# A dense output projection whose softmax sums travel over DRAM, in a gated cross-attention and experts kernel

## The chip, the cores and the metric

The kernel runs on one core of a Trainium2 chip. The metric is device time in microseconds of one execution, as the median of three runs. TensorE (PE) multiplies matrices, VectorE (DVE), ScalarE (ACT) and GpSimd (POOL) compute on vectors, and SyncE (SP) issues nearly all transfers of this kernel. Each engine works through its own instructions in order and waits on semaphores for the others.

## What is computed

Eight batches of 512 tokens with 256 features go through gated attention of 16 heads (16 features each) over 512 context rows and the causal part of the batch's own rows, an output projection with a bias, and then one of eight experts per token. Cut to the attention:

```
q = layernorm(x) @ Wq;  k, v = split(concat(ctx, layernorm(x)) @ Wkv)
attn = softmax(causal(q @ k.T * 16 ** -0.5))
x = x + tanh(g_xattn) * (concat_heads(attn @ v) @ Wout + bout)
x = x + tanh(g_ffn) * expert_of_token(layernorm(x))
```

The division by the softmax's sum is done after `attn @ v`: the kernel multiplies v by the unnormalised exponentials, has a column of ones beside v that yields the sums, and divides the result.

## The kernel before

Four stages run one after the other. `setup` builds constants and scales the projection weights by tanh of the gate. `project` makes q, k and v of all batches, splits q and k in three bf16 parts and stores them in DRAM. `attend` is the attention loop, with the output projection, the second normalisation and the choice of experts of the batch before woven into it as a "tail". `experts` sorts and computes the experts' work.

In `attend` a batch has four quads `q` of four heads, and a quad 16 steps `u`. At each step TensorE makes scores with the keys on the partitions (`key_scores`, L1004) and, for a quad or two ahead, scores with the queries on the partitions for the maxima (`row_scores`, L985 to L987); at every second step from 5 on it multiplies exponentials and values (`values`, L1016). ScalarE takes the exponentials (L943), VectorE the maxima (L683). Psum buffers are two for row scores and three for key scores, in one ring each with the tail's products. SyncE in each quad loads the stack of q and k for a later quad (12 transfers, L119), the values (L125), in quads 0 and 1 a part of the experts' second weights (L594), and sends the maxima's shift (L570, at step 11), for which TensorE waits at the head of the next quad.

The output of a quad, `psO`, has each head on 32 partitions: 16 of features and 16 that hold sums. The ones are set in another group of four columns for each quad (`SN`), with zeros elsewhere, so the sums of the four quads can be added into one tile without overwriting each other (`gather` on GpSimd, L630). VectorE inverts this tile in four pieces (`sums`, L698) and spreads it with a shuffle (L707) for each quad, at steps 4 to 14 of quad 0 of the next batch, and GpSimd divides (`divide`, L636). `project_out` (L1026) then multiplies four tiles `ot` of 128 partitions, of which half carry no features, with `wout`, that has zeros on those rows; the bias comes in through a row of sums. The tail's places are tables: `TAIL_ROW` (psA products: 0 to 3 are the projections of 128 rows each, 7 the gate scores, 8 the ranks), `TAIL_COL` (psS products: 4 and 5 the transposes, 6 the reduced rows), `TAIL_DVE` for VectorE. Batch 0 has no tail, batches 1 to 7 have that of the batch before, and the tail of batch 7 runs by itself behind the loop, together with the split of the experts' first weights in high and low halves (`load_w1` L401, `high_w1` L407, `low_w1` L413): four loads of 2 MB over two buffers, so load 2 waits for the low half of 0 (VectorE) and load 3 for that of 1 (GpSimd).

In `project`, VectorE first writes selection rows into the key stacks (`select`, L287), GpSimd clears the value tiles and writes the ones (L229, L232); then batch after batch is normalised, transposed and multiplied.

## Time and profile before

| What | us |
|---|---|
| median of 3 runs (1319.96 to 1320.64) | 1320.26 |
| the profiled execution | 1319.6 |
| its span, first to last instruction | 1317.9 |
| setup block | 0 to 8.4 |
| project | 8.7 to 200 |
| attend: maxima ahead of the loop | 202 to 228 |
| attend: loop of 8 batches | 228 to 1017.8 |
| attend: tail of the last batch | 1017.8 to 1074 |
| experts | 1074 to 1318 |

| Engine | busy us | share |
|---|---|---|
| PE | 1184.6 | 90% |
| DVE | 872.5 | 66% |
| ACT | 718.7 | 55% |
| POOL | 296.7 | 23% |

The shares are means over stages with different limits. A busy time counts the union of an engine's instructions; since matmuls are pipelined and their ends modelled, they overlap in the chronological views. A row of a chronological view gives the start from the span's begin, the length, the engine, the line in the program, the operation with output and inputs, how many follow each other, and in brackets how long the engine had been idle and who released it.

### The profile page before, as it was taken

How to read it: one execution, taken by the hardware profiler on the slowest of the kernel's cores; microseconds unless marked ns; L12 is line 12 of the kernel's file. 1: busy time of each engine (PE TensorE's matmuls, PEld its weight loads, DVE VectorE, ACT ScalarE, POOL GpSimd, SP SyncE). 2: the span in 40 equal slices, each digit the busy share in tenths (PEclk: the TensorE clock that was granted, in tenths of full speed). 3: DMA queues.
4: the chain of work that ended last, by engine and by line, in shares of the span. 5: the costliest groups of instructions: out<-in, count | busy, mean ns of one | idle time of the engine just before them, and what ended most of it. 6: DMA issues, size and time to landing. Idle time of an engine off the chain costs nothing. (4 is left out here: it accounts for less than half of the span.)

```text
span 1317.9 us, 29188 instructions
## 1 busy us (share of the span) xinstructions
PE 1184.6 (90%) x9266; PEld 677.4 (51%) x9267; DVE 872.5 (66%) x1493; ACT 718.7 (55%) x1585; POOL 296.7 (23%) x275
## 2 busy tenths in 40 slices
PE   3998987999999999999999999999998429999997
PEld 1655552443544544444534444444442318999997
DVE  7443327778768768768768867867861636666765
ACT  1554550767567567566566566666666514444443
POOL 5433330001202202202202202202202421111111
PEclk9999995999999999999999999999999659999999
DMA  3599951747438437437536635634401646666663
GB/s 128 218 296 261 353 233 53 129 68 125 70 62 142 73 54 123 98 54 120 101 53 109 113 53 105 117 53 96 76 2 57 232 157 229 237 227 230 224 232 112
DMA packets 85381, 180.36 MB, mean 137 GB/s; under 512 B 11534, under 2 KB 52177, under 8 KB 79058
## 3 DMA queue, kind: packets, MB, share of 16 engines
q1 hardware_dynamic: 81874, 171.24, 52.2%
q0 software_dynamic: 3456, 8.46, 1.8%
q8 instruction: 29, 0.48, 0.1%
q14 instruction: 22, 0.18, 0.1%
HBM read 91.36 MB, written 46.35 MB: 104 GB/s over the span
## 5 line engine op out<-in xcount | busy, mean ns | idle before, releaser
L683 DVE TENSOR_REDUCE nm<-psA 128x1 f32<-128x640 f32 (+3 forms) x512 | 510.8, 1017 | 156.5 <-PE psA L987 153.6
L943 ACT ACTIVATE wide<-psS 128x512 f32<-128x512 f32 (+1 forms) x896 | 451.3, 573 | 245.2 <-PE psS L1007 126.4
L1004 PE MATMUL psS<-W 104*128 104x512 bf16 (+3 forms) x1024 | 298.7, 347 | 25.0 <-ACT wide L943 23.8
L1016 PE MATMUL psO<-wide,W 128*32 128x512 f32 (+3 forms) x2048 | 229.3, 532 | 0.0
L1004 PEld LDWEIGHTS psS<-W 104*128 104x128 bf16 x1024 | 92.4, 98 | 241.3 <-ACT wide L943 183.3
L985 PE MATMUL psA<-W 96*128 96x512 bf16 x512 | 201.8, 394 | 12.2 <-PEq L178 7.5
L986 PE MATMUL psA<-W 96*128 96x128 bf16 (+3 forms) x512 | 157.3, 307 | 0.0
L1344 ACT ACTIVATE g<-fH,b1T 128x128 f32<-128x128 f32 x320 | 91.5, 369 | 117.7 <-PE fH L1433 112.3
L1433 PE MATMUL fH<-hh,wide 128*128 128x128 bf16 x1920 | 122.1, 221 | 5.0 <-DVE hh L1370 5.0
L1433 PEld LDWEIGHTS fH<-hh,wide 128*128 128x128 bf16 x1920 | 115.2, 99 | 7.4 <-issue 5.7
L987 PE MATMUL psA<-mask_q,identb 128*128 128x128 bf16 x512 | 115.1, 225 | 0.0
L1444 PE MATMUL fY<-W,gh 128*128 x640 | 111.3, 273 | 0.4
L1007 PE MATMUL psS<-mask_k,identb 128*128 128x128 bf16 x512 | 99.2, 220 | 0.0
L278 DVE SCALAR_TENSOR_TENSOR rest<-psQ,part 128x512 f32<-128x512 f32 x48 | 32.0, 682 | 88.8 <-ACT part L311 82.6
L1444 PE MATMUL fY<-W,gl 128*128 x320 | 87.2, 273 | 0.0
L1324 POOL DMA_INDIRECT out_dram<-res,ids x40 | 39.5, 988 | 204.1 <-DVE res L1394 202.4
L987 PEld LDWEIGHTS psA<-mask_q,identb 128*128 128x128 bf16 x512 | 50.7, 99 | 66.5 <-issue 8.5
L630 POOL TENSOR_TENSOR lsum<-lsum,ot 128x512 f32<-128x512 f32 x16 | 20.2, 1265 | 285.6 <-ACT ot L951 278.9
L242 POOL TENSOR_TENSOR part<-rest,part 128x512 bf16<-128x512 f32 x48 | 55.9, 1168 | 100.9 <-ACT part L318 100.3
L1026 PE MATMUL psA<-wout,ot 128*128 128x256 f32 x256 | 64.8, 400 | 15.1 <-POOL ot L636 11.5
L985 PEld LDWEIGHTS psA<-W 96*128 96x128 bf16 x512 | 50.4, 98 | 45.7 <-DVE nm L683 13.9
L1016 PEld LDWEIGHTS psO<-wide,W 128*32 128x32 f32 x2048 | 43.8, 108 | 50.1 <-issue 32.0
(167 smaller groups left out, 1384.2 us busy)
## 6 DMA issues: line engine op xcount, KB each, us to landing
wide<-W SPq DMA_DIRECT2D x40, 1024.0 KB
W<-qk_parts SPq DMA_DIRECT2D x192, 128.0 KB, 5.2
qk_parts<-part SPq DMA_DIRECT2D x16, 1152.0 KB, 5.4
v_quads<-vs SPq DMA_DIRECT2D x8, 2048.0 KB, 7.6
W<-v_quads SPq DMA_DIRECT2D x32, 512.0 KB, 6.9
W<-qk_parts SPq DMA_DIRECT2D x192, 64.0 KB, 4.6
stage<-in_L_ffn_w_dram SPq DMA_DIRECT2D x16, 512.0 KB, 7.6
wide<-in_L_ffn_w_dram SPq DMA_DIRECT2D x4, 2048.0 KB, 7.8
```

What stands on the lines that cost most here:

```text
L683: dve.tensor_reduce(nm[q % 2][:, i, h:h + 1], ps[:, 0:TM + (i + 1) * P], AX.X, ALU.max, negate=True).then_inc(row_read, 1)
L943: act.activation(pr[g % 2][:, h, 512 * k:512 * k + width(bank)], psS[cols_r.bank(kind, "exp", q, u, k)][:, 0:width(bank)], ACT.Exp).then_i ...
L985: pe.matmul(ps[:, 0:TM], mine, ks[q][0:SROWS, h, 0:TM], start=True, stop=True)
L986: pe.matmul(ps[:, TM:nk], mine, ks[q][0:SROWS, h, TM:nk], start=True, stop=False)
L987: pe.matmul(ps[:, nk - P:nk], c["identb"][:], c["mask_q"][:], start=False, stop=True).then_inc(row_done, 1)
L1004: ins = pe.matmul(ps[:, at:at + nq], ks[q][0:SROWS + MROWS, h, kb * P:(kb + 1) * P], qs[q][0:SROWS + MROWS, h, q0:T], start=True, stop=not ...
L1007: ins = pe.matmul(ps[:, at:at + P], c["identb"][:], c["mask_k"][:], start=False, stop=True)
L1016: ins = pe.matmul(psO[32 * h:32 * h + 32, q0:T], vq[q][:, kb, h, :], pr[g % 2][:, h, at:at + T - q0], start=kb == 0, stop=kb == KB - 1)
L1026: ins = pe.matmul(ps[:, 0:D], ot[q][:, n * P:(n + 1) * P], c["wout"][:, q, :], start=q == 0, stop=q == QUADS - 1)
L1344: ins = act.activation(g[r % 2][:, f, :], psH[2 * (r % 2) + j][:, k, :], ACT.Gelu, bias=b1T[:, bass.ds(e * FC + f, 1)])
L1433: ins = pe.matmul(psH[2 * p + j][:, k, :], own[p][:, kc, a, f * P:(f + 1) * P], hh[p][:, kc, b, :], start=n == 1, stop=n == 3 * KC)
L1444: ins = pe.matmul(psY[p][:, 0:D], (gl if b else gh)[p][:, f, :], W2[:, bass.ds(at + (f * 2 + a) * D, D)], start=f == 0 and m == 0, stop=f ...
```

## The change

Three things change.

The output of a quad is repacked by SyncE (`repack`): for each of its four heads one transfer moves the 16 feature rows to their place in one of two dense tiles `pk`, and one writes a row of sums to DRAM (`sums_d`). All columns beside v are ones now, so one memset replaces the zeros and ones. `collect` reads the sums of a batch back as 128x64, VectorE inverts them in one instruction (`inverse_sums`, at step 12 of quad 0), `spread` writes the inverse to DRAM, waits for that, and reads it back in 16 transfers, each broadcasting one head's row to its 16 partitions. GpSimd adds the bias to the residual rows and divides two tiles instead of four. `project_out` has two matmuls instead of four. `gather`, the shuffles and `osb`, `lsum` are gone.

The tail moves: projections from steps 2, 4, 6, 8 of quad 1 to 4, 6, 8, 10, ScalarE's normalisation from steps 2 and 3 of quad 2 to 4 and 5, transposes, reduced rows, gate scores and ranks one step back.

In `project`, the loads of the first two batches and of the weights are issued by SyncE within the setup block, the first memset of the values too, and `select` is called at the ends of the first two batches.

```diff
-SN = DH // QUADS
+CH = 8
+PK = 16 * 2 * HQ
...
+        def load(sp, b, p):
+            sp.dma_start(xc[p][:, 0:NB, :], ctx[bass.ds(b, 1)].rearrange("a (n p) d -> p (a n) d", p=P)).then_inc(x_in[p], 16)
+            sp.dma_start(xc[p][:, NB:KB, :], x[bass.ds(b, 1)].rearrange("a (n p) d -> p (a n) d", p=P)).then_inc(x_in[p], 16)
+
+        def first_loads(sp):
+            load(sp, 0, 0)
+            sp.dma_start(wq_s[:], wq.rearrange("(c p) n -> p c n", p=P)).then_inc(w_in, 16)
+            sp.dma_start(wkv_s[:], wkv.rearrange("(c p) n -> p c n", p=P)).then_inc(w_in, 16)
+            load(sp, 1, 1)
+
+        def fill(pool, p):
+            pool.memset(vs[p][:], 1.0).then_inc(ones_set, 1)
+
+        before(first_loads, lambda pool: fill(pool, 0))
...
-                load(0, 0)
-                sp.dma_start(wq_s[:], wq.rearrange("(c p) n -> p c n", p=P)).then_inc(w_in, 16)
-                sp.dma_start(wkv_s[:], wkv.rearrange("(c p) n -> p c n", p=P)).then_inc(w_in, 16)
-                load(1, 1)
...
-                for p in range(2):
-                    pool.memset(vs[p][:], 0.0).then_inc(ones_set, 1)
-                    pool.wait_ge(ones_set, (1 + QUADS) * p + 1)
-                    for q in range(QUADS):
-                        pool.memset(vs[p][:, q, :, :, DH + SN * q:DH + SN * (q + 1)], 1.0).then_inc(ones_set, 1)
-                        pool.wait_ge(ones_set, (1 + QUADS) * p + q + 2)
-                    if p == 0:
-                        rstd(0)
+                rstd(0)
+                fill(pool, 1)
...
+                    if isinstance(i, int) and i == 0:
+                        select(2 * p)
+                        select(2 * p + 1)
...
-                select(0)
-                select(1)
                 moments(0, 0)
                 normalise(0, 0)
-                select(2)
-                select(3)
...
-        osb = sb("osb", [P, T], F32)
-        lsum = sb("lsum", [P, T], F32)
-        ot = [sb(f"ot{q}", [P, T], F32) for q in range(QUADS)]
+        raw = [sb(f"raw{p}", [P, T], F32) for p in range(2)]
+        pk = [sb(f"pk{k}", [P, T], F32) for k in range(KC)]
+        ot = [sb(f"ot{k}", [P, T], F32) for k in range(KC)]
+        lc = sb("lc", [P, T // CH], F32)
+        li = sb("li", [P, T // CH], F32)
...
-        TAIL_ROW = {(1, 2): 0, (1, 4): 1, (1, 6): 2, (1, 8): 3, (2, 13): 7, (3, 5): 8}
-        TAIL_COL = {(2, 6): 4, (2, 8): 5, (2, 10): 6}
+        TAIL_ROW = {(1, 4): 0, (1, 6): 1, (1, 8): 2, (1, 10): 3, (2, 14): 7, (3, 6): 8}
+        TAIL_COL = {(2, 7): 4, (2, 9): 5, (2, 11): 6}
...
+                def repack(n, q):
+                    sp.wait_ge(o_out, n + 1)
+                    for h in range(HQ):
+                        o, r = 64 * (q % 2) + DH * h, raw[q % 2]
+                        sp.dma_start(pk[q // 2][o:o + DH, :], r[32 * h:32 * h + DH, :]).then_inc(pk_in[q % 2], 16)
+                        sp.dma_start(sums_d[HQ * q + h:HQ * q + h + 1, :], r[32 * h + DH:32 * h + DH + 1, :]).then_inc(pk_in[q % 2], 16)
+
+                def collect(tb):
+                    for p in range(2):
+                        sp.wait_ge(pk_in[p], 2 * PK * (tb + 1))
+                    sp.dma_start(lc[:], sums_d.rearrange("h (c n) -> (h c) n", c=CH)).then_inc(l_in, 16)
+
+                def spread(tb):
+                    sp.wait_ge(l_inv, tb + 1)
+                    sp.dma_start(inv_d.rearrange("h (c n) -> (h c) n", c=CH), li[:]).then_inc(l_st, 16)
+                    sp.wait_ge(l_st, 16 * (tb + 1))
+                    for k in range(KC):
+                        for h in range(P // DH):
+                            o = P // DH * k + h
+                            sp.dma_start(hT[DH * h:DH * (h + 1), k, :], inv_d[o:o + 1, :].to_broadcast([DH, T])).then_inc(r_in, 16)
...
+                        if q == 1 and not first:
+                            sp.wait_ge(ot_done, KC * b)
+                        if not (first and q == 0):
+                            repack(n - 1, (q - 1) % QUADS)
+                        if q == 0 and not first:
+                            collect(b - 1)
...
+                        if q == 0 and not first:
+                            spread(b - 1)
...
+                repack(B * QUADS - 1, QUADS - 1)
+                collect(B - 1)
                 for w in range(4):
                     if w >= 2:
                         sp.wait_ge(w1_lo[w - 2], 1)
                     load_w1(sp, c, w1, w, w1_in)
+                    if w == 0:
+                        spread(B - 1)
...
-                def gather(b, q):
-
-                    pool.wait_ge(o_out, QUADS * b + q + 1)
-                    if q > 1:
-                        pool.wait_ge(l_out, (QUADS - 1) * b + q - 1)
-                    pool.tensor_tensor(lsum[:], osb[:] if q == 1 else lsum[:], raw[q][:], ALU.add).then_inc(l_out, 1)
-
                 def divide(tb):
 
-                    for q in range(QUADS):
-                        pool.wait_ge(r_out, QUADS * tb + q + 1)
-                        pool.tensor_tensor(ot[q][:], raw[q][:], hT[:, q % 2, :], ALU.mult).then_inc(ot_done, 1)
+                    pool.wait_ge(x_in, 16 * (tb + 1))
+                    pool.tensor_tensor(xres[:], xres[:], c["boutb"][:].unsqueeze(1).to_broadcast([P, NB, D]), ALU.add).then_inc(xb_done, 1)
+                    pool.wait_ge(r_in, 16 * (P // DH) * KC * (tb + 1))
+                    for k in range(KC):
+                        pool.tensor_tensor(ot[k][:], pk[k][:], hT[:, k, :], ALU.mult).then_inc(ot_done, 1)
...
-                        if q >= 2:
-                            gather(b, q - 1)
                         if q == 0 and not first:
-                            gather(b - 1, QUADS - 1)
...
-                def sums(tb, part):
-
-                    if part < 4:
-                        dve.wait_ge(l_out, (QUADS - 1) * (tb + 1))
-                        piece = lsum[:, part * P:(part + 1) * P]
-                        ins = dve.reciprocal(piece, piece)
-                        if part == 3:
-                            ins.then_inc(l_inv, 1)
-                    else:
-                        q = part - 4
-                        dve.wait_ge(l_inv, tb + 1)
-                        if q >= 2:
-                            dve.wait_ge(ot_done, QUADS * tb + q - 1)
-                        dve.sem_inc(passed_dve, 1)
-                        dve.stream_shuffle(hT[:, q % 2, :], lsum[:],
-                                           [DH + SN * q + k % SN for k in range(32)]).then_inc(r_out, 1)
-
+                def inverse_sums(tb):
+
+                    dve.wait_ge(l_in, 16 * (tb + 1))
+                    dve.reciprocal(li[:], lc[:]).then_inc(l_inv, 1)
...
-                            dve.wait_ge(x_in, 16 * tb + 16)
+                            dve.wait_ge(xb_done, tb + 1)
...
-                TAIL_DVE = ((1, 2), (1, 4), (1, 6), (1, 8), (1, 9), (1, 9), (1, 10), (1, 11), (1, 12), (1, 13), (1, 15), (2, 13),
-                            (2, 14), (2, 15), (3, 0), (3, 1), (3, 2), (3, 3), (3, 4), (3, 5), (3, 6), (3, 7))
-                SUMS = {4: 0, 5: 1, 7: 2, 8: 3, 10: 4, 11: 5, 13: 6, 14: 7}
+                TAIL_DVE = ((1, 4), (1, 6), (1, 8), (1, 10), (1, 11), (1, 11), (1, 12), (1, 13), (1, 14), (1, 15), (2, 1), (2, 14),
+                            (2, 15), (3, 0), (3, 1), (3, 2), (3, 3), (3, 4), (3, 5), (3, 6), (3, 7), (3, 8))
...
-                            if q == 0 and u in SUMS and not first:
-                                sums(b - 1, SUMS[u])
+                            if (q, u) == (0, 12) and not first:
+                                inverse_sums(b - 1)
...
-                                    if q == 1 and not first:
-                                        act.wait_ge(ot_done, QUADS * b)
-                                    if q >= 2 and not first:
-                                        act.wait_ge(row_done, rows_r.count(b, kind, "tail", 3))
-                                    act.activation(raw[(q - 1) % QUADS][:], psO[:], ACT.Copy).then_inc(o_out, 1)
+                                    if q == 3 or not first:
+                                        act.wait_ge(pk_in[(q - 1) % 2], PK * (2 * b + (1 if q == 3 else 0 if q > 0 else -1)))
+                                    act.activation(raw[(q - 1) % 2][:], psO[:], ACT.Copy).then_inc(o_out, 1)
...
-                                    if (q, u) in ((2, 2), (2, 3)):
-                                        normal(b - 1, u - 2)
+                                    if (q, u) in ((2, 4), (2, 5)):
+                                        normal(b - 1, u - 4)
...
-                    pe.wait_ge(ot_done, QUADS * tb + QUADS)
+                    pe.wait_ge(ot_done, KC * tb + KC)
                     wait(pe, row_read, rows_r.reused(b, kind, name, n))
                     ps = psA[rows_r.bank(kind, name, n)]
-                    for q in range(QUADS):
-                        ins = pe.matmul(ps[:, 0:D], ot[q][:, n * P:(n + 1) * P], c["wout"][:, q, :], start=q == 0, stop=q == QUADS - 1)
+                    for k in range(KC):
+                        ins = pe.matmul(ps[:, 0:D], ot[k][:, n * P:(n + 1) * P], c["wout"][:, k, :], start=k == 0, stop=k == KC - 1)
...
-                sp.wait_ge(cleared, 1)
-                for h in range(HQ):
-                    sp.dma_start(c["wout"][32 * h:32 * h + DH, :, :],
-                                 wout.rearrange("(q h d) n -> h d q n", q=QUADS, h=HQ)[h]).then_inc(wload, 16)
-
-                sp.dma_start(c["wout"][DH:DH + 1, 0, :], bout.rearrange("(a n) -> a n", a=1)).then_inc(wload, 16)
-                sp.wait_ge(wload, 16 * (HQ + 1))
+                sp.dma_start(c["wout"][:], wout.rearrange("(k p) n -> p k n", p=P)).then_inc(wload, 16)
+                sp.dma_start(c["boutb"][:], bout.rearrange("(a n) -> a n", a=1).to_broadcast([P, D])).then_inc(wload, 16)
+                first_loads(sp)
...
+                fill(pool)
```

TensorE in the loop, quad 1, before: from the row scores of step 2 (`psA<-W`) over the projection (`psA<-wout,ot`) to the key scores of step 3 (`psS<-W`).

```order
727 L985 MATMUL psA<-W 128x512
728 L986 MATMUL psA<-W 128x384
729 L987 MATMUL psA<-mask_q,identb 128x128
730 L1022 ISA
731 L99 REGISTER_ALU
732 L1026 MATMUL psA<-wout,ot 128x256 x4
733 L99 REGISTER_ALU
734 L1004 MATMUL psS<-W 128x512
735 L99 REGISTER_ALU
736 L1004 MATMUL psS<-W 128x512
```

The same engine after: the end of step 3, all of step 4, and then the projection.

```order
737 L997 MATMUL psA<-mask_q,identb 128x128
738 L100 REGISTER_ALU
739 L1014 MATMUL psS<-W 128x512
740 L100 REGISTER_ALU
741 L1014 MATMUL psS<-W 128x512
742 L100 REGISTER_ALU
743 L995 MATMUL psA<-W 128x512
744 L996 MATMUL psA<-W 128x128
745 L997 MATMUL psA<-mask_q,identb 128x128
746 L1032 ISA
747 L100 REGISTER_ALU
748 L1036 MATMUL psA<-wout,ot 128x256 x2
```

The first projection comes two steps later and has two matmuls.

SyncE in the loop, from the values' load of quad 0 to the first stack load of quad 1, before.

```order
196 L125 DMA W<-v_quads 128x1024
197 L594 ISA
198 L594 DMA stage<-in_L_ffn_w_dram 128x4x256
199 L568 REGISTER_ALU
200 L570 DMA W<-mT 8x4x512
201 L99 REGISTER_ALU
202 L119 ISA
203 L119 DMA W<-qk_parts 16x4x512
```

After: from the wait ahead of the weights' load of quad 0 (repacking and `collect` stand ahead of it) to the stack load of quad 1.

```order
204 L100 ISA
205 L623 ISA
206 L623 DMA stage<-in_L_ffn_w_dram 128x4x256
207 L570 REGISTER_ALU
208 L572 DMA W<-mT 8x4x512
209 L589 DMA inv_sums<-li 128x64
210 L590 REGISTER_ALU
211 L594 DMA hT<-inv_sums 16x512 x16
212 L100 REGISTER_ALU
213 L120 ISA
214 L120 DMA W<-qk_parts 16x4x512
```

The inverse sums' way through DRAM stands between the shift and the next stack load; 8 transfers of the repacking and the reading of the sums stand ahead of the weights' load.

## Rows read from the trace of the kernel before

**Rows 1.** The page: its first line.
```profile
span 1317.9 us, 29188 instructions
```

**Rows 2.** Stretches (quads 2, 1, 2, 0): us; busy PE, PEld, DVE, ACT, POOL; PEclk; DMA.
```profile
365.50:393.10 27.60, 25.02 (x186) 11.27 (x185) 16.98 (x23) 18.43 (x38) 2.21 (x2) 1.00 0.43 64
...
436.50:465.50 29.00, 28.27 (x198) 15.06 (x197) 20.54 (x35) 15.22 (x31) 5.92 (x6) 1.00 0.45 78
465.50:494.70 29.20, 26.62 (x186) 11.52 (x185) 16.98 (x23) 18.42 (x38) 2.28 (x2) 0.94 0.40 60
...
516.60:538.20 21.60, 21.20 (x166) 9.19 (x164) 20.46 (x29) 14.86 (x31) 3.86 (x4) 1.00 0.63 105
```

**Rows 3.** Order of time, TensorE, a quad 1: start us, us, engine, line, operation.
```profile
441.38 1.94 PE L1026 MATMUL psA<-wout,ot 128*128 128x256 f32 x8
...
443.16 0.60 PE L1004 MATMUL psS<-W 104*128 104x512 bf16 x2
...
444.08 0.59 PE L1004 MATMUL psS<-W 104*128 104x512 bf16 x2
...
445.56 1.99 PE L1026 MATMUL psA<-wout,ot 128*128 128x256 f32 x8 [0.55 <-DVE nm L683]
```

**Rows 4.** Order of time, SyncE, the same place.
```profile
433.59 0.76 SPq L570 DMA_DIRECT2D W<-mT  x1
436.56 5.74 SPq L119 DMA_DIRECT2D W<-qk_parts  x12
```

**Rows 5.** Groups by line: VectorE's reciprocals; GpSimd's divisions (ns min/median/max).
```profile
L698 DVE RECIPROCAL lsum<-lsum 128x128 f32<-128x128 f32 x32 | 29.7, 937 | 14.5 <-POOL lsum L630 14.5
...
L636 POOL TENSOR_TENSOR ot<-ot,hT x24: 1264/1275/1282, 334.3 to 1027.9; 128x512 f32<-128x512 f32 x24
```

**Rows 6.** Transfers: issue and landing of L612; issues by line.
```profile
L612 SPq DMA_DIRECT2D sorted_rows<-pad x8: 332/332/385, 1060.5 to 1068.4; - x8
...
DMA to landing us min/median/max: 1.7/1.8/2.6
...
frow<-sorted_rows SPq DMA_DIRECT2D x40, 130.0 KB, 2.0
```

**Rows 7.** Order of time and a stretch of 1.5 us, TensorE, a quad 2.
```profile
472.68 0.39 PE L1004 MATMUL psS<-W 104*128 104x512 bf16 x1 [1.33 <-ACT wide L943]
...
476.00:477.50 1.50, 1.50 (x9) 0.13 (x2) 0.39 (x1) 0.03 (x1) 0.00 (x0) 0.50 0.83 232
```

**Rows 8.** End of the last batch: order of time, the chain, one stretch.
```profile
1017.80 25.57 SPq L401 DMA_DIRECT2D wide<-in_L_ffn_w_dram  x4
...
1025.78 3.62 ACT L407 ACTIVATE W<-wide 128x4096 bf16<-128x4096 f32 x1 [7.37 <-DMA wide<-in_L_ffn_w_dram]
...
1029.21 10.10 PE L1026 MATMUL psA<-wout,ot 128*128 128x256 f32 x32 [11.47 <-POOL ot L636]
...
1035.02 7.96 POOL L413 TENSOR_TENSOR W<-wide,W 128x4096 bf16<-128x4096 f32 x1 [5.87 <-ACT W L407]
...
1055.32 0.59 ACT L919 ACTIVATE redT<-psS 16x512 f32<-16x512 f32 x1 [0.18 <-PE psS L1042]
...
1077.16 3.86 DMA frow<-sorted_rows
...
1020.50:1022.00 1.50, 0.00 (x0) 0.00 (x0) 1.50 (x3) 0.00 (x0) 0.00 (x0) 0.84 0.97 393
```

**Rows 9.** Start of the kernel: order of time; normalise's durations (ns min/median/max).
```profile
2.59 1.86 SPq L1163 DMA_DIRECT2D wout<-in_L_xattn_Wout_dram  x4
...
6.17 0.58 POOL L1205 TENSOR_TENSOR wn<-wn,half 8x1 f32<-8x1 f32 x1 [1.71 <-DVE wn L1220]
...
8.70 3.52 POOL L229 MEMSET vs<- 128x4096 f32 x1 [1.95 <-POOLq L1154]
...
16.67 1.41 DVE L255 BATCH_NORM_STATS2 st<-xc 128x6 f32<-128x256 f32 x4
...
L268 DVE TENSOR_SCALAR xc<-xc,mv,rs x4: 396/403/3500, 20.3 to 24.3; 128x256 f32<-128x256 f32 x4
```

More of the change, by code:

```diff
@@ L202, in _ @@
                         sp.wait_ge(tr_done, 4 * b + 4)
[L203 removed]
+                        load(sp, b + 2, b % 2)
                     store(b)
@@ L890, in _ @@
                 iterate(dve, body)
-                for part in range(8):
-                    sums(B - 1, part)
+                inverse_sums(B - 1)
                 parts = tail(B - 1, B - 1, END, "end")
@@ L1151, in setup @@
         sel_set = sem("sel_set")
[L1152 to L1153 removed]
+        load, wload, built, ints_set, tanh_done, step, norm_done, scaled, tr = (
+            sem(n) for n in ("g_load", "w_load", "built", "ints_set", "tanh_done", "step", "wg_norm", "scaled", "wg_tr"))
         with nc.Block() as block:
```

44 lines of the change are left out of this document (21 added, 23 removed).

## The prediction

> **What bounds the kernel now.** I read the slice view first, then the table by stretch, then the chronological views of the places that the diff touches. The span is 1317.9 us [rows 1] inside a profiled execution of 1319.6 us; the median of the runs is 1320.26 us. From about 229 to 1017 us the attention loop runs, 8 batches of 4 quads (a quad is four heads). In it TensorE is busy nearly everywhere [rows 2]: 21.20 of 21.6 us in quad 0, 28.27 of 29.0 us in quad 1, which holds the output projection of the batch before. VectorE and ScalarE have 1 to 14 us to spare there. So in the loop only two things count: TensorE work, and waits of TensorE. Quad 2 is the odd one: 27.6 us in one batch, 29.2 us in the next [rows 2], with ScalarE as the releaser of TensorE's waits and, in the longer kind, a stretch at a granted clock of 0.50 (1.2 GHz) [rows 7]. Ahead of the loop lies the projection of q, k and v (to about 195 us), whose start is a chain of single steps [rows 9]; behind it lies the end of the last batch (1017.8 to 1074 us), a chain again [rows 8], and then the experts, which the change leaves alone.
>
> **Start.** Today the input loads are issued only after the setup block; VectorE then copies two selection blocks, and they and GpSimd's memsets get in each other's way: bn_stats starts at 16.67 us, some 8 us after the loads were issued at the head of the block that the memset opens at 8.70 [rows 9]. After the change the loads go out during setup, behind four small loads and two weight loads of some 0.46 us each (1.86 us for four [rows 9]), so from about 3.5 us, and at 11.5 us at the latest the rows are there by that same 8 us; selection leaves this place. What is late next is the setup block's own end: GpSimd's first memset, 3.5 us [rows 9], now stands in it behind its power step, which ends at 6.17 + 0.58 = 6.75 us. That gives 10.3 us. But VectorE's copies and tensor_scalars wait while GpSimd runs a memset: one of the normalise steps took 3500 ns where the others took 403 [rows 9]. Three such small steps of setup come after 7 us, so I put the end of setup at 11.5 us and bn_stats at 11.9 instead of 16.67: **-4.8 us**. Bounds: -6.2 if the memset holds nobody up, -4 if the barrier costs more. The selection copies go to the ends of the first two batches, where VectorE has done its last remainder step and waits while TensorE makes v and the next batch's first product: nothing; if that cover were gone, two copies (some 4.5 us) would stand in front of a remainder step.
>
> **Quad 1, what it gains.** A projection of 128 rows goes from four matmuls to two. Today a step with it takes 443.16 - 441.38 = 1.78 us of TensorE [rows 3]; half is 0.89, four times per batch: -3.56 us. VectorE loses four reciprocals of 937 ns and four shuffles from quad 0 [rows 5]; TensorE waits for 0.4 us in all there [rows 2], so this frees nothing in quad 0, but it removes the wait for VectorE in quad 1 (0.55 us shown [rows 3], some 0.7 with its neighbours). GpSimd's work is off the path. Together -4.3 us per batch.
>
> **Quad 1, what it pays.** The inverse sums now travel over DRAM, and the projection waits for them. Set on the batch of [rows 3, 4]: VectorE can take its reciprocal after step 12 of quad 0, at about 434.5, and 128x64 is half of 937 ns: 435.0. SyncE has just sent the shift (433.59 + 0.76), so the write to DRAM goes out at 435.1. A store of that kind lands in 1.7 to 2.6 us, median 1.8 [rows 6]: 436.9. Then 16 loads of 16x512 are issued one after the other. No such row exists; the nearest below is 332 ns for an issue [rows 6], the nearest above 746 for the broadcast of the shift (0.76 in [rows 4]); in between lie 5.74/12 = 0.48 [rows 4] and 1.86/4 = 0.47 [rows 9]. These loads are plain and need no register, so I take 0.40: the last goes out at 436.9 + 15 x 0.40 = 442.9 and lands 2.0 us later, 444.9. GpSimd's two multiplications, 1.27 us each [rows 5], end at 447.5. TensorE reaches the first projection, now at step 4, at 441.38 plus the steps 3 and 4 of 0.92 us each (444.08 - 443.16), that is at 443.3, and waits **4.2 us**. With 0.33 per issue and 1.7 to land it waits 2.9; with 0.48 and 2.2, 5.6. Nothing behind the waiting matmul can pass it, and since TensorE is the bound, nothing gives the wait back. The next stack load of SyncE also starts 6.5 us later, which is harmless: it is needed in quad 2.
> A wait of this size can lower the clock. Behind the last batch TensorE stops at 1017.7, and between 1020.5 and 1022 its granted clock falls from 1.00 towards 0.50, from 2.4 to 1.2 GHz [rows 8]. The price of one such stretch is 29.2 - 27.6 = 1.6 us [rows 2]. I take it in two of three batches: 1.0. Sum for quad 1: -4.3 + 4.2 + 1.0 = +0.9, times 7 batches = **+6.3 us**.
> The Trainium skill ("TensorE: Matmul & The Clock Gate", section "HAM oscillation — how this bites in real kernels") holds that a DMA wait inside each iteration makes the array start slow again every time; by it the price would fall due in all 7 batches, +4 us more in the sum.
>
> **Quad 2.** The four normalisations of ScalarE move from steps 2 and 3 to steps 4 and 5. At steps 0 to 3 ScalarE has two exponentials for every 0.92 us of TensorE work and copies the output as well, so it has no room there; from step 4 on TensorE has the value matmuls of the quad too, and ScalarE room. TensorE's idle time there is 27.60 - 25.02 = 2.6 us [rows 2], 1.33 us of it before one matmul [rows 7]. I take 1 us less of it and a slightly rarer slow clock: **-8 us** over 7 batches (bounds 0 and -15).
>
> **The end of the last batch.** Here nothing covers the new path. Now: TensorE is done at 1017.8 and the first projection starts at 1029.21 [rows 8]. After: the copy of the output, eight transfers of the repacking from 1018.45 (about 0.4 each), landed at 1023.6; the sums read back, 1025.6; reciprocal, 1026.1. Meanwhile SyncE has issued the first 2 MB weight load at about 1024, and the write of the inverse stands behind it. A row load of 130 KB that lands in 2.0 us by itself took 3.86 behind a 1 MB load [rows 6, 8]; a 2 MB load needs about 8 us (issued 1017.80, used 1025.78 [rows 8]). So the inverse lands at about 1032, its 16 loads go out until 1038.6, and only then is the second weight load issued. From there the chain is today's, shifted: landed 1046.6, split by ScalarE in 3.62 (until 1050.2), low half on GpSimd in 7.96 (until 1058.2; today 1035.02 + 7.96 = 1042.98), and the fourth load waits for that. ScalarE splits it and then copies the reduced rows, today 12.3 us after the low half ends, at 1055.32 [rows 8]; gates and scatter follow. After: 1058.2 + 12.3 = 1070.5, **+15 us**. GpSimd's rstd, which also queues behind its low half, ends at 1060 and is just ahead of this. Bounds: +11 if the write of the inverse isn't held up by the weight load, +19 with slow issues.
> The Trainium skill ("DMA: Bandwidth & Descriptors", section "Queues, rings and completion order") has each engine take descriptors of one issuer's ring in order, which is the dear case; were small transfers free to pass, the sum would be 4 us lower.
>
> **Sum.** -4.8 + 6.3 - 8 + 15 = +8.5 on 1319.6, so 1328.1; the median stands 0.7 above the profiled execution: **1329 us**.
>
> **Rivals.** (a) The inverse arrives in time. It needs about 4 us less than I reckon between step 12 of quad 0 and step 4 of quad 1: for it speaks that each row gives only a likely value, and that TensorE may be held up by ScalarE before step 4, as in quad 2; against it that three hops of about 2 us, 16 issues and 2.5 us of GpSimd must fit into 8.3 us. Then 7 x -4.3 = -30, and the sum is -4.8 - 30 - 8 + 15 = -28: 1292 us. Halfway (a wait of 2.9 or less without the slow clock, quad 2 at -13, start at -6, the end at +11) it is still faster, 1303 us. (b) The 16 broadcast loads cost what the shift's broadcast costs, 0.75 each: 5.3 us more of wait in each of 7 batches and at the end, +42: 1371 us. (c) The ends cancel: quad 2 gains its full 15, the end costs 12 and the rest is as reckoned: 1319 us, no change.
>
> **Chances.** Forecast with its own range 1322 to 1348: 0.58. (a) with its halfway form, 1288 to 1315: 0.24. (b): 0.08. (c): 0.10. A measurement of this kernel can tell about 0.2% (2.6 us) from no change. Faster 0.26, same 0.12, slower 0.62. The range must take in half of (a) and the lower part of (b): 1301 to 1350.
>
> **What would show it.** In quad 1 TensorE should stand at the first projection with GpSimd's multiplication as releaser, 3 to 5.6 us, seven times; if that wait is under 1 us, (a) holds. The 16 loads should stand 0.35 to 0.5 us apart. A quad 2 should have under 2 us of idle TensorE. bn_stats should start at about 12 us. The first row load of the experts should be issued at about 1074.7 + 15 plus what the loop adds. The forecast falls if the hops are shorter than the rows of today's transfers, or if TensorE comes to its projection later than its own work demands.

## The result and the profile after

The changed kernel takes 1343.01 us (median; 1342.13 to 1345.27), the kernel before 1320.11 us beside it: 1.0177 times as long (interval 1.0160 to 1.0195), +22.9 us where +8.5 was forecast. The profiled execution took 1342.47 us with this span, 22.7 us more than in [rows 1]:

```profile
span 1340.6 us, 29141 instructions
```

The loop is divided here by the moments at which ScalarE copies a quad's output, at step 2 of the next quad; "quad 1" runs from the copy within it to the copy within quad 2. Sums over the seven batches that hold a tail (from traces, us):

| stretch | before | after | difference | forecast |
|---|---|---|---|---|
| start to the first copy | 254.71 | 249.30 | -5.4 | -4.8 |
| quad 0 | 153.5 | 151.1 | -2.4 | 0 |
| quad 1 | 200.8 | 224.1 | +23.2 | +6.3 |
| quad 2 | 195.9 | 184.5 | -11.4 | -8 |
| quad 3 | 147.6 | 150.3 | +2.7 | 0 |
| last copy to the experts' first row load | 56.9 | 72.9 | +16.0 | +15 |
| experts | | | 0.0 | 0 |

Quad 1 alone misses by 16.9 us, more than the whole 14.4; what the other stretches miss by nearly cancels. The stretches of TensorE, by windows (us; busy us; granted clock; DMA share; GB/s) are, in the changed kernel, for quads 1 and 2 of one batch (they answer to [rows 2]):

```profile
core 0: us, PE busy (x), PEclk, DMA share, GB/s
439.23:470.63 31.40, 26.76 (x182) 0.89 0.58 103
...
470.63:497.39 26.76, 25.42 (x186) 1.00 0.46 71
```

and the same stretches of quads 1 and 2 in the kernel before:

```profile
441.89:470.56 28.67, 28.12 (x198) 1.00 0.44 78
470.56:499.77 29.21, 26.63 (x186) 0.94 0.40 59
```

In quad 1 TensorE is busy 1.4 us less and idle 4.1 us more. TensorE's and GpSimd's rows in time show the wait (start, length, instruction, idle time before it and who ended it):

```profile
440.88 0.22 PE L997 MATMUL psA<-mask_q,identb 128*128 128x128 bf16 x1
445.38 2.07 PE L1036 MATMUL psA<-wout,ot 128*128 128x256 f32 x4 [4.28 <-POOL ot L666]
...
451.06 1.08 PE L1036 MATMUL psA<-wout,ot 128*128 128x256 f32 x4
```

```profile
442.77 2.48 POOL L666 TENSOR_TENSOR ot<-pk,hT 128x512 f32<-128x512 f32 x2 [27.19 <-DMA hT<-inv_sums]
```

The first projection takes 2.07 us, the second 1.08. Windows of 2 us tell why: the granted clock falls while TensorE waits and comes back only about 4 us after it has restarted.

```profile
442.00:444.00 2.00, 0.00 (x0) 0.65 0.52 139
444.00:446.00 2.00, 0.62 (x2) 0.50 1.04 129
446.00:448.00 2.00, 2.00 (x6) 0.50 1.11 120
448.00:450.00 2.00, 2.00 (x12) 0.64 1.11 116
450.00:452.00 2.00, 2.00 (x14) 1.00 1.21 126
```

SyncE's rows show the trip: the write of the inverse, then the 16 broadcast loads (x16), 7.26/16 = 0.45 us each:

```profile
432.62 0.34 SPq L589 DMA_DIRECT2D inv_sums<-li  x1
434.07 7.26 SPq L594 DMA_DIRECT2D hT<-inv_sums  x16
441.63 3.33 SPq L120 DMA_DIRECT2D W<-qk_parts  x7
```

After the last batch (answers to [rows 8]), rows of SyncE, ScalarE, GpSimd and TensorE:

```profile
1030.23 0.35 SPq L585 DMA_DIRECT2D lc<-sums  x1
1030.62 0.44 SPq L400 DMA_DIRECT2D wide<-in_L_ffn_w_dram  x1
1032.53 0.33 SPq L589 DMA_DIRECT2D inv_sums<-li  x1
1038.72 7.26 SPq L594 DMA_DIRECT2D hT<-inv_sums  x16
1046.03 1.02 SPq L400 DMA_DIRECT2D wide<-in_L_ffn_w_dram  x2
```

```profile
1024.51 0.60 ACT L977 ACTIVATE raw<-psO 128x512 f32<-128x512 f32 x1 [0.98 <-PE psO L1026]
...
1054.26 3.62 ACT L406 ACTIVATE W<-wide 128x4096 bf16<-128x4096 f32 x1 [12.08 <-DMA wide<-in_L_ffn_w_dram]
...
1077.15 0.57 ACT L930 ACTIVATE redT<-psS 16x512 f32<-16x512 f32 x1
```

```profile
1057.95 7.93 POOL L412 TENSOR_TENSOR W<-wide,W 128x4096 bf16<-128x4096 f32 x1 [7.83 <-ACT W L406]
```

The write of the inverse (1032.53) lands only at 1038.7, behind the weight load, the second weight load goes out at 1046.03 behind the 16 broadcasts, and GpSimd's low half ends at 1065.9. From the copy of the output to the copy of the reduced rows it is 1077.15 - 1024.51 = 52.6 us, before 1055.32 - 1017.81 = 37.5: +15.1.

### The profile page after: what moved, and what is told of

Its sections match the earlier page's. It is cut to its first block and busy times, and to the rows that moved or that the text cites. A ratio compares the mean times of both kernels' runs of the same rounds, so it can differ in the third digit from the quotient of the medians.

```text
span 1340.6 us, 29141 instructions
## 1 busy us (share of the span) xinstructions
PE 1163.9 (87%) x9138; PEld 655.2 (49%) x9139; DVE 830.4 (62%) x1405; ACT 716.2 (53%) x1585; POOL 266.4 (20%) x235
## 5 line engine op out<-in xcount | busy, mean ns | idle before, releaser
L1014 PE MATMUL psS<-W 104*128 104x512 bf16 (+3 forms) x1024 | 303.5, 348 | 21.2 <-ACT wide L954 19.2
L995 PE MATMUL psA<-W 96*128 96x512 bf16 x512 | 202.7, 396 | 14.4 <-PEq L193 7.5
L1036 PE MATMUL psA<-wout,ot 128*128 128x256 f32 x128 | 42.6, 468 | 58.9 <-POOL ot L666 58.9
L672 POOL DMA_INDIRECT sorted_rows<-row,slots x32 | 35.6, 1114 | 261.7 <-DVE slots L826 254.4
L242 POOL TENSOR_TENSOR part<-rest,part 128x512 bf16<-128x512 f32 x48 | 63.9, 1336 | 94.2 <-ACT part L317 93.8
```

The costliest lines, as they stand in the source:

```text
L242: pool.tensor_tensor(part[p][hf][:, 2, k * 512:(k + 1) * 512], rest[u % 2][:], part[p][hf][:, 1, k * 512:(k + 1) * 512], ALU.subtract).the ...
L995: pe.matmul(ps[:, 0:TM], mine, ks[q][0:SROWS, h, 0:TM], start=True, stop=True)
L1014: ins = pe.matmul(ps[:, at:at + nq], ks[q][0:SROWS + MROWS, h, kb * P:(kb + 1) * P], qs[q][0:SROWS + MROWS, h, q0:T], start=True, stop=not ...
```

## The experiments

All are built from the changed kernel unless said otherwise; "quad 1" and so on are stretches as in the table. Times are medians; ratios are to the kernel before on the same chip, with their 95% interval. As a whole the changed kernel has 1.0177.

**late4: is it the place of the projections?**

```diff
-        TAIL_ROW = {(1, 4): 0, (1, 6): 1, (1, 8): 2, (1, 10): 3, (2, 14): 7, (3, 6): 8}
-        TAIL_COL = {(2, 7): 4, (2, 9): 5, (2, 11): 6}
+        TAIL_ROW = {(1, 8): 0, (1, 10): 1, (1, 12): 2, (1, 14): 3, (3, 1): 7, (3, 9): 8}
+        TAIL_COL = {(2, 10): 4, (2, 12): 5, (2, 14): 6}
...
-                                    if (q, u) in ((2, 4), (2, 5)):
+                                    if (q, u) in ((2, 7), (2, 8)):
```

> The changed kernel with the four projections of quad 1 four steps later (steps 8, 10, 12, 14 instead of 4, 6, 8, 10) and what follows them in quads 2 and 3 shifted by about as much. Theory (the early projection is the cost: in each of 7 batches TensorE waits 4.3 us for GpSimd's multiplication and then runs 2.0 us longer for the granted clock of 0.50): four steps are some 5.6 us, so both go, quad 1 is 25.2 us instead of 31.5, and the time is 1343 - 7 x 6.3 = 1299. Rival (the work after the projection is what has no room: normalisation and gate now collide with the exponentials or with the next quads): quads 2 and 3 grow by 3 us or more per batch, and the time stays at 1315 to 1322.

Measured: 1292.3 us, ratio 0.9798 (0.9781 to 0.9814), some 50 us faster than the changed kernel (1343.0) and faster than the kernel before as well. TensorE's windows of quads 1 and 2:

```profile
431.13:457.77 26.64, 25.12 (x182) 1.00 0.69 122
457.77:483.19 25.42, 25.02 (x186) 1.00 0.52 78
```

The wait for GpSimd is gone in six batches (0.5 us is left in the last one), the slow clock is gone in all seven, and the sum of quad 1 falls by 38.7 us. Quads 2 and 3, where the rival expected a loss, gain too, 9.2 and 3.2 us: with the normalisations at steps 7 and 8, quad 2 has 0.4 us of idle time left. Quad 1 isn't at the 25.2 us of the theory, though: in five of seven batches it has a new wait for VectorE's maxima of 1.12 to 1.21 us. Here is TensorE's row of one, then VectorE's row beside GpSimd's, 3 us ahead of it:

```profile
537.02 0.39 PE L994 MATMUL psA<-W 96*128 96x512 bf16 x1 [1.21 <-DVE nm L709]
```

```profile
534.14 2.09 DVE L717 TENSOR_TENSOR mp<-nm,mp 128x16 bf16<-128x16 f32 x1
```

```profile
534.07 2.13 POOL L689 TENSOR_TENSOR W<-stage,W 128x1024 f32 x1 [0.27 <-POOL W L686]
```

A subtraction of 128x16, tiny, takes 2.09 us, exactly as long as the weight splitting that GpSimd has begun 0.07 us ahead of it, and the maxima behind it come late.

**late2: how long must the wait be to cost the clock?** The projections stand between their places in the changed kernel and those in late4. The tail in quads 2 and 3 is that of the changed kernel, except for VectorE's last steps of the statistics, which move back too.

```diff
-        TAIL_ROW = {(1, 4): 0, (1, 6): 1, (1, 8): 2, (1, 10): 3, (2, 14): 7, (3, 6): 8}
+        TAIL_ROW = {(1, 6): 0, (1, 8): 1, (1, 10): 2, (1, 12): 3, (2, 14): 7, (3, 6): 8}
```

> The changed kernel with the four projections only two steps later (steps 6, 8, 10, 12), the rest of the tail where it was except the last steps of the statistics. Two steps are some 2.8 to 3.5 us, so the wait of 4.3 us shrinks to about 1. Theory A (the slow clock comes from a long wait, a short one leaves the granted clock at 1.00): 3.3 + 2.0 us less in 7 batches, 1306. Theory B (any wait at this place costs the slow clock): 3.3 us less, 1320.

Measured: 1315.9 us, ratio 0.9975 (0.9963 to 0.9988). The row is TensorE's first projection in one of the middle batches; the windows are quad 1 of that batch and of the last one:

```profile
542.69 1.13 PE L1035 MATMUL psA<-wout,ot 128*128 128x256 f32 x4 [1.36 <-POOL ot L666]
```

```profile
536.45:563.22 26.77, 25.01 (x182) 1.00 0.67 121
...
928.71:959.76 31.05, 27.86 (x182) 0.89 0.13 33
```

In the five middle batches the wait is 1.31 to 1.36 us and the clock stays at 1.00, as theory A has it; theory B falls. In the first batch the wait is 2.33 us and in the last 2.78, and there the slow clock is back (31.05 us). The total misses A by 10 us: those two quads 1, two quads 2 at a clock of 0.94 (28.4 instead of 26.8 us) and the last quad 3 at 0.90 (16.5 instead of 15.3 us). These quads 2 and 3 aren't slow in the changed kernel. In the two quads 2 TensorE's waits are 0.36 and 0.98 to 0.99 us, the same as in four others at 1.00 (0.36 and 0.96 to 0.98), so the length of a single wait doesn't settle it; two_hold shows this again.

**two_loads and two_hold: what makes the trip long?**

```diff
-                        for h in range(P // DH):
-                            o = P // DH * k + h
-                            sp.dma_start(hT[DH * h:DH * (h + 1), k, :], inv_d[o:o + 1, :].to_broadcast([DH, T])).then_inc(r_in, 16)
+                        o = P // DH * k
+                        sp.dma_start(hT[:, k, :], inv_d[o:o + P // DH, :].unsqueeze(1).to_broadcast([P // DH, DH, T])).then_inc(r_in, 16)
```

> The changed kernel with the 16 broadcast loads of the inverse (one per head, 16x512 each) written as 2 loads of 128x512 each with the same descriptors. Theory (the trip is bound by SyncE's issues, 0.45 us each): the issues take 1.5 us instead of 7.3, the multiplications start some 6 us earlier, the wait in quad 1 goes from 4.3 us to nothing and with it the slow clock; the end of the last batch is 6 us shorter too: 1343 - 44 - 6 = 1293. Rival (the loads are bound by their data: in the 8 us around them the DMA share is above 1.0): the last load lands when it did, the wait stays, 1343.

Measured: 1334.0 us, ratio 1.012 (1.0101 to 1.0140): only 9 us less than the changed kernel. Rows of SyncE and GpSimd:

```profile
430.17 1.31 SPq L593 DMA_DIRECT2D hT<-inv_sums  x2
431.75 5.77 SPq L120 DMA_DIRECT2D W<-qk_parts  x12
```

```profile
439.69 2.48 POOL L665 TENSOR_TENSOR ot<-pk,hT 128x512 f32<-128x512 f32 x2 [28.06 <-DMA hT<-inv_sums]
```

The issues shrink from 7.3 to 1.3 us as expected, but GpSimd can use the data only 9.5 us after the first issue (430.17 to 439.69); in the changed kernel it was 434.07 to 442.77 = 8.7. Seven waits of 2.1 to 5.1 us remain. The theory of the issues falls as it was put. The rival needs a second look, since the 12 stack loads, formerly behind the trip, now run beside it: from 433 to 439 us the DMA share is 0.94 to 1.12. In the changed kernel it is only 0.12 to 0.31 from 434 to 442 us, while the 16 loads are issued, so there the issues do set the pace. two_hold differs from two_loads in this:

```diff
+                            if q == 1:
+                                wait(sp, pv_done, 4 * n)
                             load_stack(sp, ar, parts_d, bn, qn)
-                            wait(sp, pv_done, 4 * n)
+                            if q != 1:
+                                wait(sp, pv_done, 4 * n)
```

> The kernel with two broadcast loads instead of 16, and in quad 1 the 12 stack loads held back until the value matmuls of the quad before are done, so that they no longer run beside the two broadcasts (with them beside it, the second broadcast was used 9.5 us after the first was issued, though both were issued in 1.3 us). Theory (the broadcasts shared the DMA engines with the stack loads): they land in 3 to 4 us, the wait of TensorE in quad 1 goes, quad 1 is about 26.7 us instead of 31.4, and the time is 1334 - 6 x 4.7 = 1306. Rival (a broadcast of 128x512 out of 8 rows of DRAM takes its 8 us by itself): the wait stays, 1334, and the stack loads come later.

Measured: 1307.9 us, ratio 0.9911 (0.9893 to 0.9929), 26 us less than two_loads. Rows of SyncE and GpSimd, then windows of TensorE:

```profile
428.32 1.30 SPq L593 DMA_DIRECT2D hT<-inv_sums  x2
432.36 5.78 SPq L120 DMA_DIRECT2D W<-qk_parts  x12
```

```profile
434.08 2.49 POOL L668 TENSOR_TENSOR ot<-pk,hT 128x512 f32<-128x512 f32 x2 [24.26 <-DMA hT<-inv_sums]
```

```profile
433.46:461.70 28.24, 26.51 (x182) 0.94 0.63 106
532.50:558.22 25.72, 24.84 (x182) 1.00 0.69 116
629.01:655.58 26.57, 24.84 (x182) 1.00 0.67 112
```

The stack loads now begin 4.0 us behind the first broadcast instead of 1.6, and with that the broadcasts are there after 5.8 us instead of 9.5 (the 3 to 4 us expected was too little). So both matter: the 16 issues, and, once these are merged, the stack loads that share the DMA engines. While the two broadcasts run alone the DMA share is 0.49 at 137 GB/s, half of the 16 engines (window; length; busy time and count of TensorE, its weight loads, VectorE, ScalarE and GpSimd; clock; share; GB/s):

```profile
431.00:432.00 1.00, 1.00 (x19) 0.51 (x17) 0.91 (x2) 0.98 (x3) 0.00 (x0) 1.00 0.49 137
```

The Trainium skill ("DMA: Bandwidth & Descriptors", section "Rules for kernel authors") says that a transfer whose outermost dimension is smaller than 16 is confined to at most that many engines; the merged form has 8 heads outermost, and the row agrees with it. The three windows of quad 1 also show how the clock goes: with a wait of 1.37 us in the first (436.70) the clock was 0.94 and TensorE was busy 1.7 us longer; with 0.53 and with 1.36 us in the other two it stayed at 1.00.

**quad2_alone and quad2_late: does quad 2 gain by itself?** Both are the kernel before with other places of the tail only (the first has those of the changed kernel, the second those of late4).

```diff
-        TAIL_COL = {(2, 6): 4, (2, 8): 5, (2, 10): 6}
+        TAIL_COL = {(2, 7): 4, (2, 9): 5, (2, 11): 6}
...
-                                    if (q, u) in ((2, 2), (2, 3)):
-                                        normal(b - 1, u - 2)
+                                    if (q, u) in ((2, 4), (2, 5)):
+                                        normal(b - 1, u - 4)
```

> The kernel before with nothing but the places of quads 2 and 3: normalisations at steps 4 and 5 of quad 2 instead of 2 and 3, and the transposes, the reduction and the gate one step later, as in the changed kernel. Its output projection, its sums and its start stay as they are. Theory (the gain of quad 2 comes from these places alone): quad 2 is 26.8 us in every batch, 10 to 11 us less in all, quad 3 gives 2 to 3 back: 1320 - 8 = 1312. Rival (the slow clock in every other quad 2 hangs on what quad 1 did, which is unchanged here): quad 2 still alternates, only 0.85 us less in each, 7 x 0.85 less 2.7: 1317.

Measured: 1312.4 us, ratio 0.9946 (0.9929 to 0.9963). Quad 2 is 26.76 or 26.77 us in each of the six batches, the sum 11.4 us less, to a tenth the gain of the changed kernel; quad 3 gives 5.0 back. The alternation was due to the places alone, the rival falls.

> The kernel before with the tail of quads 2 and 3 at the places of the late4 kernel: normalisations at steps 7 and 8, transposes at 10 and 12, reduction at 14, gate from quad 3, step 1 on. Projection, sums and start as before. In late4 a quad 2 took 25.42 us against 27.6 and 29.1 before, 20.6 us less in all. Theory (that gain has nothing to do with the dense projection): 1320 - 20.6 - 0.5 = 1299. Rival (it needs the shorter or later quad 1): no better than 1311.

Measured: 1309.7 us, ratio 0.9933 (0.9912 to 0.9954). Quad 2 takes 25.42 us, 20.6 less in all, as in late4: that gain has nothing to do with the projection. But the total missed 1299: quad 3 grew by 4.8 us, quad 0 by 3.0, the end by 1.9 and the start by 1.2 us. Rows of VectorE and GpSimd in a quad 3:

```profile
497.48 1.30 DVE L770 TENSOR_TENSOR eq<-lg,lmax 128x32 f32<-128x32 f32 x1
```

```profile
497.46 1.27 POOL L630 TENSOR_TENSOR lsum<-lsum,ot 128x512 f32<-128x512 f32 x1 [24.23 <-ACT ot L950]
```

GpSimd's adding of the sums, which only the old form of the projection needs, holds up a step of the gate that now falls beside it, and the maxima behind it, for which TensorE then waits 0.76 us. In late4 the same quad 3 (21.92 us instead of 22.84) has no such row. Quad 0, where the rest of VectorE's sums stands, I put down to the same kind of overlap, without having shown it.

**start_back: the start.** Loads, memset and selection rows back where they were.

```diff
-        before(first_loads, lambda pool: fill(pool, 0))
+        before(lambda sp: None, lambda pool: None)
...
+                first_loads(sp)
...
-                    if isinstance(i, int) and i == 0:
-                        select(2 * p)
-                        select(2 * p + 1)
```

> The changed kernel with the start undone: the first rows and the projection weights are loaded at the head of the projection block, GpSimd's first memset stands there too, and VectorE writes the selection rows around the first statistics. Theory: the attention loop starts 5.4 us later, as the traces of the two kernels show, and nothing else changes: 1343 + 5.4 = 1348. Rival (the selection copies at the ends of the first two batches took some of it back, so that undoing gives them back): +4 or less.

Measured: 1346.7 us, ratio 1.0209 (1.0192 to 1.0226): 3.7 us slower than the changed kernel, nearer to the rival's figure. The first copy of the output comes at 252.62 us, 3.3 later. But it isn't the rival's cause: bn_stats starts at 15.91 us there, and in the kernel before at 16.67 [rows 9], so some of the 5.4 us is the shorter setup (two loads of the output weights instead of five, no memset ahead of them), which start_back keeps. How the rest (about 1.3 us) comes about is open, and may be spread: the first copy differs by up to 2.8 us among the eight traces that share the changed start (248.4 to 251.2, mean 249.9) and by 2.7 us among the three with the old one (253.3 to 255.9, mean 254.6). One trace of each can't tell 3.3 from 5.4 us.

**end_act: the end.** ScalarE issues the first two weight loads of W1 right after its last copy of the output; SyncE does the trip and then the last two.

```diff
-                for w in range(4):
-                    if w >= 2:
-                        sp.wait_ge(w1_lo[w - 2], 1)
+                spread(B - 1)
+                for w in range(2, 4):
+                    sp.wait_ge(w1_lo[w - 2], 1)
                     load_w1(sp, c, w1, w, w1_in)
-                    if w == 0:
-                        spread(B - 1)
...
+                for w in range(2):
+                    load_w1(act, c, w1, w, w1_in)
```

> The changed kernel with, after the last batch, the first two 2 MB loads of W1 issued by ScalarE right after its copy of the output instead of by SyncE around the trip of the inverse. Nothing changes in the loop. Theory (the end is bound by the order in one queue: the write of the inverse stands 6.2 us behind the first weight load, the second weight load behind the 16 broadcasts): inverse written in 1.4 us, weights landed at about 1033 and 1039, the projections 5 us and GpSimd's low half 12 us earlier: -13, 1330. Rival (not the queue but the shared DMA engines hold the small write up): the write still takes 6 us, only the weights come earlier: -8, 1335. If the weights aren't on the path at all: 1343 or, with a write in 1.4 us, 1338.

Measured: 1340.1 us, ratio 1.0166 (1.0144 to 1.0188); from the last copy to the experts' first row load 68.1 us instead of 72.9. The whole time is only 2.9 us below that of the changed kernel and the two intervals overlap, so it is the stretch that shows the gain. Rows of SyncE:

```profile
1028.22 0.43 SPq L580 DMA_DIRECT2D sums<-raw  x1
1034.01 0.35 SPq L585 DMA_DIRECT2D lc<-sums  x1
1038.68 0.35 SPq L589 DMA_DIRECT2D inv_sums<-li  x1
1040.16 7.29 SPq L594 DMA_DIRECT2D hT<-inv_sums  x16
```

The weights are there early, but the small transfers are held up though they stand in another queue: SyncE, which waits for all eight transfers of the repacking, can issue the read of the sums only 5.8 us after the last of them (1028.22 to 1034.01; 1.4 in the changed kernel), and this read lands in 4.1 us instead of 1.7. Only the write of the inverse, which leaves when the weights have landed, is quick (1.5 us). So the queue's order isn't needed for a delay, sharing the engines is enough, in kind as the rival had it. It gave 8 us for the gain, the stretch shows 4.8. The Trainium skill ("DMA: Bandwidth & Descriptors", section "Queues, rings and completion order") has each DMA engine take turns between the queues; the rows here show that beside 2 MB loads the small transfers still came some 4 us late.

**late4_small and late4_end: what more is to be had at the end?** late4_small is late4 with two broadcasts, the sums of a quad in one transfer, and this:

```diff
+                spread(B - 1)
                 for w in range(4):
...
-                    if w == 0:
-                        spread(B - 1)
```

> The late4 kernel (1292) with a shorter trip of the sums: the four rows of sums of a quad go out in one transfer ahead of the four pieces of the output (5 issues instead of 8), the inverse comes back in 2 loads instead of 16, and after the last batch the whole trip goes ahead of the first weight load. In the loop nothing hangs on it. Theory (the end hangs on the second weight load, which can be issued only behind the broadcasts): repacking 977, sums back 981, inverse written 983, broadcasts issued 984.5, both weight loads issued by 986 instead of 996; with two loads sharing the engines the second is there at 999.5 instead of 1003.3, and everything behind it comes 4 us earlier: 1288. Rival (the end hangs on the projections, which start 9 us earlier, at 990 instead of 999): 1283.

Measured: 1288.9 us, ratio 0.9766 (0.9748 to 0.9783), the fastest: 2.3% less than the kernel before. The projections start 7.9 us earlier than in late4, but the end is only 3.1 us shorter (69.4 us from the last copy to the first row load). Counted from the last copy, the split of the second weight load and GpSimd's low half begin 4.1 us earlier than in late4, which is the theory that the end hangs on this load. About 1 us of it is lost: GpSimd's low half now runs beside VectorE's statistics, and a conversion of 128x4 numbers that took 0.17 us in late4 (first row) takes 3.82 us (second row), until that low half ends at 1010.7.

```profile
1005.57 0.17 DVE L749 CAST row<-tokf 128x4 int32<-128x4 f32 x1
```

```profile
1006.89 3.82 DVE L748 CAST row<-tokf 128x4 int32<-128x4 f32 x1
```

The last two projections gain little: they start at 1002.6, because VectorE first makes its own low half (until 1002.2) and only then takes the first two.

late4_end takes the weight work out of the tail's way:

```diff
-                low_w1(pool, c, 1, w1_hi).then_inc(w1_lo[1], 1)
                 rstd(B - 1)
+                low_w1(pool, c, 1, w1_hi).then_inc(w1_lo[1], 1)
...
+                tail_copy(B - 1, B - 1, END, "end", 6)
+                gates(B - 1)
+                for w in range(2, 4):
+                    high_w1(act, c, w, w1_in, w1_hi)
```

> late4_small with the engines' orders after the last batch changed too: GpSimd makes rstd ahead of its low half of the weights, ScalarE normalises, copies and gates ahead of the third and fourth split, VectorE makes the low halves 2 and 3 after the tile tables. Theory (the 15 us of the end are waits behind weight work in each queue): the gate chain hangs on the projections alone, the reduced rows are copied at about 1010 instead of 1026, the two low halves of VectorE behind the tables give 4.4 back: 12 us less than late4, 1280. Rival (the weights set the end wherever they stand, since their four loads and splits are needed before the experts start): 1288 as late4_small, or up to 1295, since the third load now waits for nothing less and its split comes later.

Measured: 1297.3 us, ratio 0.9817 (0.9793 to 0.9840), 8.5 us slower than late4_small. Its rows of GpSimd and VectorE:

```profile
1012.04 7.92 POOL L412 TENSOR_TENSOR W<-wide,W 128x4096 bf16<-128x4096 f32 x1
```

```profile
1012.09 7.90 DVE L768 COPY row<-rs 128x4 f32<-128x4 f32 x1 [1.59 <-POOL rs L657]
```

GpSimd's rstd is early (1011.0 us against 1013.3), and GpSimd at once begins its low half, 0.05 us ahead of VectorE's copy of four numbers, which then takes 7.90 us. Neither theory had this; the new order traded one collision for a longer one (7.90 us instead of 3.82). VectorE also has two low halves behind the tables now, 8.7 us, where late4_small has one of 4.4. Together that is 4.1 + 4.3 = 8.4 us, as much as the run lost (8.5).

## Why the prediction was right or wrong

**Start: right, within its spread.** -5.4 against -4.8, and -4.8 between the means of eight traces with the new start and three with the old. GpSimd's memset did hold up three small steps of VectorE in setup (the scaling of the router weights took 3.10 us). bn_stats starts at 11.28 us, and what ended its wait was the landing of the rows and not, as forecast, the end of setup.

**Quad 1, what it gains: too much.** The 16 matmuls less are worth 3.3 us (7.6 us of projections before, 4 x 1.08 now at the full clock), not 3.56, and TensorE's other waits in this stretch shrink by 0.2 us, not 0.7: the 0.55 us for VectorE go, but 0.36 us for ScalarE come. Together -3.5 instead of -4.3: +5.6 us over seven batches.

**Quad 1, the wait: right in the middle, not at the ends.** 4.28 to 4.49 us in five batches against 4.2, with every link near its estimate (broadcasts 0.45 us apart instead of 0.40, the write landed in 1.4 us instead of 1.8). The first batch waits 5.41 us, the last 5.92: in the first the 16 loads take 8.2 us to be issued, in the last the write of the inverse takes 2.7 us to land. The seven waits sum to 33.2 us against 7 x 4.2 = 29.4; 2.9 of these 3.8 us come from the two ends, for which the forecast had no term. Why these two are slower wasn't tested.

**Quad 1, the slow clock: the step that failed.** "I take it in two of three batches: 1.0" priced it from a 1.6 us stretch of quad 2. It came in all seven batches. At a clock of 1.00 (two_hold) a quad 1 with these projections has 24.84 us of TensorE work; in the changed kernel it has 26.6 to 26.9 in six batches and 27.7 in the last, at a clock of 0.85. So the slow clock cost 1.7 to 2.9 us each time, some 14 us in all against 7 forecast, the largest single part of the miss. With the 5.6 and 3.8 us above this makes up quad 1's 16.9. The rule of the Trainium skill that a DMA wait in each iteration makes the array start slow every time ("TensorE: Matmul & The Clock Gate", section "HAM oscillation — how this bites in real kernels") was the better guide to the count: the trace has 7 of 7. late4 takes away wait and clock together and quad 1 is 38.7 us shorter: the projections' place is the largest single term of the change.

**Quad 2: right in kind.** -11.4 against -8. Idle time fell by 1.2 us a batch, near the 1 us forecast, but the slow clock didn't become slightly rarer, it went; quad2_alone shows the same sum without the rest of the change.

**Quads 0 and 3: left out.** Quad 0 gains 2.4 us; VectorE's sums no longer stand there, which may be why, but no run tests it. Quad 3 loses 2.7 us: six quads 3 have a new wait of 0.55 us for VectorE's maxima, among which the tail's last steps stand one step later (+3.7), and the last one, at a clock of 0.90 before, is at 1.00 (-1.0). That the two cancel is luck.

**End: right.** +16.0 against +15, by the chain described; held behind the weight load, then the second weight load behind the broadcasts. end_act limits the reason: small transfers are held up in a queue of their own as well, so how much of the write's 6.2 us is due to its place in the queue stays open.

**Rivals.** (a) needed the inverse to be some 4 us earlier. two_hold shortens the waits by 2.9 to 4.7 us and lands at 1307.9, in (a)'s halfway form and above its 1292: each quad 1 still waits 0.5 to 2.2 us and four of seven pay the clock. (b) fell, since an issue takes 0.45 us and not 0.75. (c) fell: quad 2 gained 11.4 us and not 15, the end cost 16 and not 12, and quad 1 wasn't as reckoned.

## What to carry to other kernels

When a value takes a detour with several hops, place its consumer by the end of the last hop and not by where it stood before; when the bound engine waits, add the clock to the wait: here 4.3 us of waiting cost 6.2 to 6.3. Merging small transfers moves the bound only if nothing else fills the DMA engines behind them: look at what the freed queue issues next. And before an engine's order is changed, see what the long GpSimd operation will then run beside.

## What was unexpected of the hardware

- The granted clock doesn't follow the length of one wait alone: in late2 five waits of 1.31 to 1.36 us left it at 1.00; in two_hold 1.26, 1.37 and 1.52 us brought it to 0.94 and 1.36 us did not; in late2 two quads 2 of six fell to 0.94 with a longest wait of 0.98 to 0.99 us; and in the kernel before every quad 2 of six waits 1.33 and then 1.01 us, and every other one of them is at 0.94. In every quad 1 with a wait of 2.07 us or more it fell. What tells the short ones apart wasn't settled.
- VectorE operations on 128x4 and 128x16 numbers took 7.90 and 2.09 us when a GpSimd operation on large tiles had begun 0.05 and 0.07 us earlier, and a 128x4 conversion that takes 0.17 us by itself took 3.82 us in late4_small. The Trainium skill calls the port pair that both use an exclusive lock held for a whole instruction ("SBUF — State Buffer", section "Who interferes with whom"); in all three the small operation ends within 0.04 us of the large one, so the rows agree.
- Small transfers of 2 and 32 KB, in a queue of their own, had all landed only 5.8 us after the last was issued when two 2 MB loads of another queue ran beside them, and after 1.4 us without them.
